# Node stage of a four-layer graph network: the turned gelu rows are copied out of PSUM by ScalarE before VectorE reads them

**Profiler page.** One profiled execution on the slowest core, in us unless ns is written; L12 is line 12 of the kernel. 1 busy time (PEld: TensorE's weight loads), 2 busy tenths in 40 slices (PEclk: granted clock), 3 DMA queues, 4 the chain that ended last, 5 costly groups with the idle time before them and its releaser, 6 DMA issues. The chain is left out here.

```text
span 3826.1 us, 45262 instructions
## 1 busy us (share of the span) xinstructions
PE 2491.3 (65%) x10538; PEld 1588.6 (42%) x10538; DVE 3320.6 (87%) x7458; ACT 2507.2 (66%) x5534; POOL 2440.8 (64%) x2202
## 2 busy tenths in 40 slices
PE   5887888788851544335545546558878885776664
PEld 3555555555530211135545445534444442443442
DVE  6999999999977899968868869969999996998876
ACT  4888888888861566646635547747777774664554
POOL 4665665665641656457767767667666633888787
PEclk9999999999885777667777777668898986665555
DMA  4789777666653999668768768723333323333332
GB/s 104 202 209 206 199 207 203 205 204 207 199 184 106 260 275 267 205 190 276 252 198 267 243 204 257 216 77 96 86 88 84 84 69 83 88 99 86 95 92 60
DMA packets 402053, 643.85 MB, mean 168 GB/s; under 512 B 127455, under 2 KB 207720, under 8 KB 401790
## 3 DMA queue, kind: packets, MB, share of 16 engines
q1 hardware_dynamic: 332030, 527.96, 45.6%
q0 software_dynamic: 69760, 113.02, 12.2%
HBM read 347.78 MB, written 296.81 MB: 168 GB/s over the span
## 5 line engine op out<-in xcount | busy, mean ns | idle before, releaser
L897 POOL DMA_INDIRECT gs_t<-table_x,slot_idx x392 | 445.3, 1136 | 313.0 <-POOLq L83 125.8
L1574 POOL DMA_INDIRECT gs_g<-table_h,slot_idx x392 | 413.9, 1056 | 152.5 <-issue 117.3
L509 POOL DMA_INDIRECT gs<-x,src_idx x200 | 222.0, 1110 | 322.7 <-DMA xd_rows<-gd 210.4
L381 PE MATMUL ps<-ident,gs_g 128*128 128x128 f32 x588 | 131.4, 365 | 370.2 <-DMA gs_g<-table_h,slot_idx 237.7
L1272 POOL DMA_INDIRECT slot_idx<-node_map,src_idx x200 | 239.5, 1198 | 195.6 <-DMA slot_idx<-node_map,src_idx 99.0
L1668 DVE TENSOR_TENSOR_SCAN agg_g<-same_seg,agg_g,ps 128x512 f32<-128x512 uint8 x147 | 187.7, 1277 | 138.4 <-PE ps L381 138.1
L1621 ACT ACTIVATE h_e_g<-zb_g,inv 128x128 f32<-128x128 f32 x392 | 125.0, 391 | 272.3 <-DVE zb_g L1683 272.2
L1842 POOL DMA_INDIRECT out<-x_t,end_idx x196 | 239.8, 1223 | 59.9 <-issue 59.0
L1574 POOL DMA_INDIRECT gs_g<-table_x,slot_idx x196 | 203.3, 1037 | 103.6 <-issue 101.5
L509 POOL DMA_INDIRECT gd<-x,dst_idx x200 | 226.6, 1133 | 60.9 <-issue 59.1
L897 POOL DMA_INDIRECT own_t<-table_x,own_idx x196 | 222.3, 1134 | 59.7 <-issue 59.7
(11 more groups left out here) (360 smaller groups left out, 9149.3 us busy)
## 6 DMA issues: line engine op xcount, KB each, us to landing
table_x<-x_b SPq DMA_DIRECT2D x147, 512.0 KB, 2.8
table_h<-h_b SPq DMA_DIRECT2D x98, 512.0 KB, 3.0
x_in<-x SPq DMA_DIRECT2D x49, 512.0 KB
y_g<-table_x SPq DMA_DIRECT2D x49, 512.0 KB, 6.4
table_h<-h_e_g SPq DMA_DIRECT2D x98, 256.0 KB, 4.0
out<-y_g SPq DMA_DIRECT2D x49, 512.0 KB, 3.9
own_g<-table_h SPq DMA_DIRECT2D x98, 256.0 KB, 4.2
pen_t<-pen_row SPq DMA_DIRECT2D x98, 256.0 KB, 4.1
```

The costliest lines, as they stand in the source:

```text
L381: last = nc.tensor.transpose(to[0:width, j * P:(j + 1) * P], t[:, j * width:(j + 1) * width], ident[:])
L509: pool.indirect_dma_start(out=to[k % 3][:, j * D:(j + 1) * D], out_offset=None, in_=x, in_offset=bass.IndirectOffsetOnAxis(ap=of[:, n:n + ...
L897: pool.indirect_dma_start(out=self.B[L % RING][g][:, t * D:(t + 1) * D], out_offset=None, in_=table, in_offset=bass.IndirectOffsetOnAxis(a ...
L1574: pool.indirect_dma_start(out=gs[c % 6][:, j * D:(j + 1) * D], out_offset=None, in_=tables[layer], in_offset=bass.IndirectOffsetOnAxis(ap= ...
```

**Starting point.**

- time, median of 3 runs: 3814.21 us (3810.26 to 3817.09)
- profiled execution: its time, its span: 3827.85 us, 3826.1 us
- whole span: DVE, ACT, PE busy: 87%, 66%, 65%
- 500 to 600 us (node stage): DVE, ACT, PE busy: 97.53, 84.14, 82.38 us; granted TensorE clock 0.90
- one iteration (L734 at 461.88 us to L734 at 483.78 us): 21.90 us
- VectorE statistics: four of `s_b` (SBUF); two of `ps` (bank): 1.43 us; 0.75 us

**Reference program.**

```python
h = x @ W                       # a self loop alone has weight 1
f = gelu(h + bias, approximate=False)
f = (f - mean(f)) / sqrt(var(f) + 1e-5) * gamma + beta
x1 = layernorm(x + (f + x))     # rows of 128
```

**Patch.** ScalarE copies each filled bank `T_G[h]` to a new buffer `g_b`, of which there are two (for odd and even chunks). The statistics and the product with gamma read that buffer. TensorE refills the bank after the copy instead of after the product, and the copy waits for the product of two chunks earlier. On ScalarE the copy of the first half stands behind the second gelu, the copy of the second half behind the store copy of `h2_rows` and ahead of `xdT`.

```diff
+        g_b = ring("g_b", 2)
@@ TensorE, turn_g
                     if c:
-                        pe.wait_ge(S("ag"), 2 * (c - 1) + h + 1)
+                        pe.wait_ge(S("g_copy"), 2 * (c - 1) + h + 1)
                     rows_times(pe, T_G[h], gT[h], centre).then_inc(S("g_ps"), 1)
@@ ScalarE
+                def copy_g(c, h):
+                    act.wait_ge(S("g_ps"), 2 * c + h + 1)
+                    if c >= 2:
+                        act.wait_ge(S("ag"), 2 * (c - 2) + h + 1)
+                    nc.scalar.copy(half(g_b[c % 2], h), T_G[h]).then_inc(S("g_copy"), 1)
...
                     if f:
                         gelu(t, 1)
+                        copy_g(t, 0)
...
                         nc.scalar.copy(half(h_b[2][c % 2], 0), T_D).then_inc(S("h2_rows"), 1)
+                    if f:
+                        copy_g(t, 1)
                     if edge(e):
@@ VectorE
-                            V.tensor_tensor(rows4(half(a_b, h)), rows4(T_G[h]), each_row(gamma0), ALU.mult).then_inc(S("ag"), 1)
+                            V.tensor_tensor(rows4(half(a_b, h)), rows4(half(g_b[a % 2], h)), each_row(gamma0), ALU.mult).then_inc(S("ag"), 1)
...
                     if live(t):
-                        v.wait_ge(S("g_ps"), 2 * t + 1)
-                        stats(LNA, t, lambda k: row_pair(T_G[0], k), 0, 2, "a_st")
+                        v.wait_ge(S("g_copy"), 2 * t + 1)
+                        stats(LNA, t, pairs(g_b[t % 2]), 0, 2, "a_st")
...
                     if live(t):
-                        v.wait_ge(S("g_ps"), 2 * t + 2)
-                        stats(LNA, t, lambda k: row_pair(T_G[1], k - 2), 2, 4, "a_st")
+                        v.wait_ge(S("g_copy"), 2 * t + 2)
+                        stats(LNA, t, pairs(g_b[t % 2]), 2, 4, "a_st")
```

**Outcome.** Run time went up by 2.3%.

The changed kernel takes 3903.57 us (median of 8 runs, 3896.07 to 3908.94) against 3816.49 us before (8 runs, 3810.26 to 3817.77): a ratio of 1.023 with a 95% interval of 1.0219 to 1.0241. It is slower by 87 us. The profiled execution has a span of 3914.0 us against 3826.1 us. One other execution of the changed kernel took 5237 us and is left out of the median.

A forecast was written before the change was run, and what follows sets the result against it. The prediction took VectorE as the node stage's limit, busy 97.5 of each 100 us. Waits of 0.85 and 0.05 us made 0.9 us per iteration; 42 x 0.9 = 38 us on 3814 gave 3852 us, range 3834 to 3864 us.

The forecast's parts named there:

- reading copies saves VectorE nothing: VectorE's product with gamma: 687 ns from a bank, 695 ns from SBUF; two bank statistics 0.75 us, four from SBUF 1.43 us.
- the first statistics would wait for a copy behind two groups of row products and a gelu: First-half statistics on VectorE: ScalarE's copy runs 477.73 to 478.32 us, so they start near 478.4 us, 0.85 us late.
- the iteration would grow by 0.9 us: Node stage: the first copy's 0.85 us wait and the second copy's 0.05 us, coming again in each 21.9 us iteration.
- the 38 us that had been predicted: Whole node stage: 42 iterations times 0.9 us of waits, added to 3814 us.
- only the 42 full iterations lose: Of the 49 chunks, some 42 run with all ScalarE groups alive; only these were charged 0.9 us each.
- the time would be 3852 us and at most 3864 us: Whole kernel: 3852 us, range 3834 to 3864 us, the high end having further waits behind ScalarE's later copies; slower 0.88.
- the second copy adds only 0.05 us: Second-half statistics: reached at 483.86 us after the first wait, when ScalarE's second copy, 483.27 to 483.86 us, ends.
- the banks' earlier release brings nothing: TensorE's refill of the banks: earlier release helps only TensorE, which has slack.
- The way named for no loss: ScalarE's second gelu 0.9 us earlier relative to VectorE would hide the copies, leaving 3814 us; within 0.2% had chance 0.08.

**Why the prediction was half right: the wait was seen, its second half was not.**

The main cause of the 87 us is that VectorE, the busiest engine of the node stage, waits in every full iteration for ScalarE's copy, 1.77 us in most of them in the trace of the changed kernel, so that an iteration grew by 1.91 us. The kernel before with no copy at all, in which VectorE's first statistics were made to wait for the ScalarE instruction behind the second gelu, took 3908.88 us against 3824.83 us, a loss as large. With the two copies in place and nobody reading them the kernel took 3830.43 us against 3824.83 us, a ratio of 1.0013 whose interval holds 1.

**That reading copies saves VectorE nothing: right.** The product with gamma went from 687 to 689 ns, one statistic from 415 to 424 ns. The Trainium skill's page "VectorE: DVE Perf Modes", section "Why PSUM operands drop a tier", keeps 32-bit operands from PSUM at the base rate, and its section "The perf-mode tier table" gives a product of two 32-bit tensors that rate from SBUF too; the trace agrees, 687 and 689 ns.

**That the first statistics would wait for a copy behind two groups of row products and a gelu, 0.85 us: right in its mechanism, and near in size for this part of the wait.** With TensorE kept busy by unused products the changed kernel's iteration fell from 23.9 to 22.98 us on average (22.8 us in most cases), with a wait of 0.70 us where ScalarE had no lag and of 0.84 us on average.

**That the iteration would grow by 0.9 us, nearly all of it the 0.85 us of that wait: the term that failed.** The wait measured 1.77 us, and the iteration grew by 1.91 us. The 0.85 us were read from one iteration in which ScalarE's row products started 0.03 us behind VectorE's scale factors. The prediction took it that they start from the factors in the same way each time, and put any later start at nothing. In the changed kernel they start about 1.09 us behind them in every iteration, and the wait is longer by nearly as much. The chain is this: TensorE's transposes of `x_b` wait for VectorE behind 2.25 us of idle time; the clock granted from there on, for 3.5 us, is 0.53, nearly all at 1.2 GHz, and eight transposes take 1.94 instead of 1.07 us; ScalarE's copies and activations behind them come late, and so do its row products, its gelu and its copy. With the unused products in the idle time the changed kernel took 3877.03 us against 3824.83 us, a ratio of 1.0131 instead of 1.023. By the difference of the two ratios the slow stretch at this place is worth some 38 us of the 87, 27 to 48 us by the interval of that run (an estimate); the products themselves still make up to 0.5 us of lag in some iterations. The 52 us left are more than the 38 us that had been predicted; by the traces 6.3 us of them are lost before the full iterations start.

**That only the 42 full iterations lose: a smaller term put at nothing.** By the traces 7.9 us of the 87 us arise ahead of them, while the pipeline fills (the first full iteration starts at 161.60 us against 153.69 us); VectorE waits 5.05 us for a copy there, near 94 us, where it had waited 2.77 us for the bank. The 1.91 us of each full iteration make up nearly all of the rest.

**That the time would be 3852 us and at most 3864 us: wrong.** The rows to see it were in the trace of the kernel before. In the iteration behind the one that was read, the same products start 1.29 us behind the factors, and the iteration still takes 21.93 us; 18 of 41 iterations have such a lag. One iteration was taken for all of them, and the slack in which the lag was hidden was the slack that the change spent. The other side was also measured: the same unused products in the kernel before raised the granted clock of 500 to 600 us from 0.90 to 0.97, left lags of up to 1.8 us behind the first iterations, and moved the time by a ratio of 1.0009 (0.9998 to 1.002). In this stage a slow clock or a late ScalarE costs only what VectorE waits for it: there about 0.4 us, in the iteration behind a lag of 1.8 us.

**That the second copy adds only 0.05 us: right as long as the first one makes VectorE late.** In the changed kernel the second statistics hardly wait. But the place is as bad as the first: with only the first copy moved ahead of the row products the wait went to the second statistics, 0.8 to 2.3 us and 1.85 us on average, and the kernel took 3895.68 us against 3814.02 us. With both moved ahead of the row products it took 3840.48 us against 3824.83 us, 1.0038, and VectorE no longer waited for the copies in full iterations.

**That the banks' earlier release brings nothing: in keeping with the traces.** With both copies early the banks are released early too, and the kernel is still 0.4% slower than before. Nor did the release make the loss: with the wait alone and the banks released as before it was as large (3908.88 us against 3824.83 us). The release was not tried by itself. The way named for no loss, ScalarE reaching its gelu 0.9 us sooner, went the other way: it reached it later.

What stays open is why in the changed kernel the clock falls ahead of the row products in every iteration, where in the kernel before it did so in 18 of 41. With the wait alone every iteration had the lag as well, of 0.95 us or more. The longer pause of TensorE ahead of the transposes fits in part: it is 2.25 us in the changed kernel, and every iteration of before with 2.26 us or more had a lag. But iterations of before with a pause of 1.58 us had it too (1.59 us in the one that starts at 417.81 us) or had none (0.03 us in the one at 461.88 us), and no run varied the pause alone.

**What to carry to other kernels.**

A buffer between two engines decouples them only if the instruction that fills it stands early in its engine's order; put behind long work it ties the reader to all that is ahead of it, and the lags of that engine, nearly free until then, are paid by the reader: here 1.77 us of wait per iteration, of which 0.7 us came from the place alone. Before a new wait is priced from a timeline, look at several iterations and take the latest producer, not the one of the iteration at hand. And where a 32-bit read of a bank takes as long as one of SBUF, as here (687 and 689 ns), the reader's own time is no reason for a copy.

**What the runs showed of the hardware.**

- The clock of TensorE can fall at the same place in every iteration of a stage: in the changed kernel 0.53 was granted in the 3.5 us behind the pause and 1.00 in the next 2.7 us, while the mean of 500 to 600 us is 0.92, even above the 0.90 of the kernel before. The mean hid what mattered: where in the iteration the slow stretch lay.
- The iterations of the changed kernel settled to the same length, 23.87 to 23.91 us over 31 of them, where those of the kernel before changed between 21.9 and 22.3 us. With only the first copy early they came in groups of four, one of 22.8 to 22.9 us and three of 24.1 to 24.4 us, which again made 95.6 us, 23.9 us each. The cause of this is not shown.
- Products whose results nobody needs gave 1% in the changed kernel, and nothing in the kernel before.
